# Local attention: the turned probabilities and the projected output in other PSUM banks, and the lower limit on the sums of squares on GpSimd

**Profile.** How to read it: one execution, slowest core, us unless ns; L and a number is a source line. 1 busy time by engine, 2 the same in 40 slices (tenths; PEclk the granted TensorE clock), 3 DMA queues, 4 the chain that set the end, 5 groups by cost and what they waited for, 6 DMA issues and landing times. The chain is left out here.

```text
span 3239.7 us, 51853 instructions
## 1 busy us (share of the span) xinstructions
PE 2844.2 (88%) x18128; PEld 1358.2 (42%) x18128; DVE 2311.4 (71%) x3159; ACT 1752.4 (54%) x3590; POOL 2070.9 (64%) x1562
## 2 busy tenths in 40 slices
PE   3899889889989577777768999999999999999698
PEld 2445445444544244445532333333333333333466
DVE  5776777677666277467557777777777777777587
ACT  3556656665665256446524555555555555555487
POOL 4788888888888455335424666666666666666332
PEclk8999999999999789889878999999999999999799
DMA  4000000000000211011000000000000000000000
GB/s 86 1 1 1 1 1 1 1 1 1 1 1 1 50 24 27 24 25 26 17 16 1 1 1 1 1 1 1 1 1 1 1 1 1 1 1 1 21 20 26
DMA packets 45811, 31.55 MB, mean 10 GB/s; under 512 B 24654, under 2 KB 38528, under 8 KB 45568
## 3 DMA queue, kind: packets, MB, share of 16 engines
q1 hardware_dynamic: 45568, 28.43, 3.8%
HBM read 17.94 MB, written 1.05 MB: 6 GB/s over the span
## 5 line engine op out<-in xcount | busy, mean ns | idle before, releaser
L1588 POOL TENSOR_TENSOR at_acc_pool<-at_acc_pool,at_pT 128x512 f32<-128x512 f32 x576 | 771.3, 1339 | 381.5 <-ACT at_pT L1461 362.2
L1461 ACT ACTIVATE at_pT<-ps 128x512 f32<-128x512 f32 x1024 | 556.2, 595 | 448.8 <-PE ps L1379 448.8
L627 POOL TENSOR_TENSOR at_acc<-at_acc,at_pT 128x512 f32<-128x512 f32 (+3 forms) x512 | 626.6, 1224 | 140.2 <-ACT at_pT L400 83.4
L1493 DVE TENSOR_REDUCE at_negm<-ps 128x1 f32<-128x2048 f32 x256 | 586.7, 2292 | 139.1 <-PE ps L1360 135.2
L1388 PE MATMUL ps<-at_pT,V 128*64 128x512 f32 x2048 | 495.9, 605 | 0.7 <-ACT at_pT L1461 0.7
L400 ACT ACTIVATE at_pT<-ps 128x512 f32<-128x512 f32 (+3 forms) x640 | 307.3, 533 | 244.5 <-PE ps L241 172.9
L499 DVE TENSOR_REDUCE at_negm<-ps 128x1 f32<-128x128 f32 (+15 forms) x256 | 325.4, 1281 | 102.7 <-PE ps L276 102.5
L1378 PE MATMUL ps<-at_q_hh,k_hl 128*128 128x512 f16 x1024 | 392.3, 383 | 0.6 <-ACT at_pT L1461 0.6
L1379 PE MATMUL ps<-at_q_ml,k_uh 128*128 128x512 f16 x1024 | 389.1, 380 | 0.0
L259 PE MATMUL ps<-at_pT,at_V 128*64 128x512 f32 (+3 forms) x1280 | 282.2, 544 | 0.6 <-ACT at_pT L400 0.6
L274 PE MATMUL ps<-at_k_hh,at_q_hl 128*128 128x512 f16 (+3 forms) x640 | 160.9, 350 | 83.2 <-DVE at_negm L499 82.0
(11 more groups left out here) (251 smaller groups left out, 5757.2 us busy)
## 6 DMA issues: line engine op xcount, KB each, us to landing
loc_vs<-loc_v SPq DMA_DIRECT2D x64, 128.0 KB, 2.3
moe_w<-L_ffn_w SPq DMA_DIRECT2D x16, 256.0 KB, 3.0
loc_wqkv<-L_ffn_wqkv SPq DMA_DIRECT2D x3, 768.0 KB, 5.3
wo<-L_attn_wo SPq DMA_DIRECT2D x2, 512.0 KB, 9.2
wq<-L_attn_Wq SPq DMA_DIRECT2D x2, 512.0 KB, 5.5
WoD<-L_attn_Wo SPq DMA_DIRECT2D x2, 512.0 KB, 6.0
out<-x SPq DMA_DIRECT2D x4, 256.0 KB, 2.3
loc_h<-xf SPq DMA_DIRECT2D x8, 127.0 KB
```

Of the source, the lines that this page charges most:

```text
L627: pool.tensor_tensor(mine[:, cols], first[:, cols], pT[(s + kt) % RING][:, cols], ALU.add).then_inc(added, 1)
L1461: nc.scalar.activation(pT[kt % RING][:], ps[:, ST + kt % 2, :], ACT.Exp).then_inc(probs_ready, 1)
L1493: nc.vector.tensor_reduce(negm[u % 2][:, m:m + 1], ps[:, MX:MX + 4, :].rearrange("p b n -> p (b n)"), AX_X, ALU.max, negate=True).then_inc ...
L1588: pool.tensor_tensor(mine[:], first[:], pT[b][:], ALU.add).then_inc(added["pool"], 1)
```

**Timings so far.**

| what | value |
|---|---|
| median of 3 runs | 3244.12 us (3239.31 to 3250.0) |
| the profiled execution, its own time | 3241.41 us |
| its span | 3239.7 us |
| mean granted TensorE clock | 0.954 |
| busy in the span: PE, DVE, ACT, POOL | 88%, 71%, 54%, 64% |

**Reference program.**

```python
h = shift_token(x)
q, k, v = split(h @ wqkv)
q = l2norm(q) * qs                 # t / clip(norm(t), 1e-12)
k = l2norm(k) * ksc
q, k = rotary_xpos(q, k)
o = local_attention(q, k, v)       # softmax over masked scores of two windows
x = x + o @ wo
h = layernorm(shift_token(x)) * lg + lb
a, g = split(h @ w1 + b1)
x = x + (a * gelu(g)) @ w2 + b2
```

**Patch.** The turned probabilities go to B_QT and B_KT in place of B_S and B_S + 1, and the projected output to B_V in place of B_QT, each with the waits that its new bank asks for. The lower limit on the sums of squares is an instruction of GpSimd, between its product L974 and its power L977.

```diff
 gpsimd
                         pool.wait_ge(ss_ready, i * NT + j + 1)
                         pool.tensor_tensor(sq[j % 2][:, :, :, half:HD], ...).then_inc(sinB_ready, 1)
+                        pool.tensor_scalar(ssc[j % 2][:], ss[j % 2][:], 1e-24, 0.0, ALU.max, ALU.add).then_inc(ssc_ready, 1)
                         pool.wait_ge(ssc_ready, i * NT + j + 1)
 tensor, q and k turned
                         if j >= 1:
                             pe.wait_ge(qT_out, i * NT + j)
-                        if j >= LAG_O - LAG_S + 1:
-                            pe.wait_ge(y_added, i * NT + j - (LAG_O - LAG_S))
 tensor, probabilities turned
                         pe.wait_ge(p_scaled, i * NT + j + 1)
-                        if tau - 1 - LAG_S < NT:
-                            pe.wait_ge(probs_ready, i * NT + tau - LAG_S)
+                        pe.wait_ge(qT_out, i * NT + min(tau - LAG_S, NT - 1) + 1)
                         for m in range(LH):
-                            mm = nc.tensor.transpose(ps[:, B_S + m // 4, ...], probs[j % RP][:, m, :], const["ident"][:])
+                            mm = nc.tensor.transpose(ps[:, B_QT + m // 4, ...], probs[j % RP][:, m, :], const["ident"][:])
 tensor, v
                             pe.wait_ge(v_out, i * NT + j)
+                        if j > LAG_O:
+                            pe.wait_ge(y_added, i * NT + j - LAG_O)
 tensor, scores
                         pe.wait_ge(qT_out, i * NT + j + 1)
-                        if tau - LAG_O >= 0:
-                            pe.wait_ge(pT_outA, i * NT + tau - LAG_O + 1)
-                            pe.wait_ge(pT_outB, i * NT + tau - LAG_O + 1)
 tensor, output projection
                         pe.wait_ge(o_out, i * NT + j + 1)
+                        pe.wait_ge(v_out, i * NT + min(tau, NT - 1) + 1)
+                        if j > 0:
+                            pe.wait_ge(y_added, i * NT + j)
-                            mm = nc.tensor.matmul(ps[:, B_QT, 0:C], oT[j % 2][:, k, :], wo[:, k, :], ...)
+                            mm = nc.tensor.matmul(ps[:, B_V, 0:C], oT[j % 2][:, k, :], wo[:, k, :], ...)
 tensor, feed-forward
-                            if u == 1:
+                            if u == 0:
                                 pe.wait_ge(y_added, i * NT + NT)
 scalar
-                        nc.scalar.activation(pT[j % 2][:, 0:4, :], ps[:, B_S, :]..., ACT.Copy).then_inc(pT_outA, 1)
+                        nc.scalar.activation(pT[j % 2][:, 0:4, :], ps[:, B_QT, :]..., ACT.Copy).then_inc(pT_outA, 1)
 vector
-                        nc.vector.tensor_copy(pT[j % 2][:, 4:8, :], ps[:, B_S + 1, :]...).then_inc(pT_outB, 1)
+                        nc.vector.tensor_copy(pT[j % 2][:, 4:8, :], ps[:, B_KT, :]...).then_inc(pT_outB, 1)
...
-                        nc.vector.tensor_scalar(ssc[j % 2][:], ss[j % 2][:], 1e-24, 0.0, ALU.max, ALU.add).then_inc(ssc_ready, 1)
...
-                        nc.vector.tensor_tensor(xf[:, j, :], ps[:, B_QT, 0:C], xf[:, j, :], ALU.add).then_inc(y_added, 1)
+                        nc.vector.tensor_tensor(xf[:, j, :], ps[:, B_V, 0:C], xf[:, j, :], ALU.add).then_inc(y_added, 1)
```

More of the change, by code:

```diff
@@ L1019, in _ @@
                         pe.wait_ge(p_scaled, i * NT + j + 1)
-                        if tau - 1 - LAG_S < NT:
-                            pe.wait_ge(probs_ready, i * NT + tau - LAG_S)
+                        pe.wait_ge(qT_out, i * NT + min(tau - LAG_S, NT - 1) + 1)
                         for m in range(LH):
-                            mm = nc.tensor.transpose(ps[:, B_S + m // 4, m % 4 * P:(m % 4 + 1) * P], probs[j % RP][:, m, :], const["ident"][:])
+                            mm = nc.tensor.transpose(ps[:, B_QT + m // 4, m % 4 * P:(m % 4 + 1) * P], probs[j % RP][:, m, :], const["ident"][:])
                         mm.then_inc(pT_turned, 1)
@@ L1079, in _ @@
                         pe.wait_ge(o_out, i * NT + j + 1)
+                        pe.wait_ge(v_out, i * NT + min(tau, NT - 1) + 1)
+                        if j > 0:
+                            pe.wait_ge(y_added, i * NT + j)
                         for k in range(INNER // P):
-                            mm = nc.tensor.matmul(ps[:, B_QT, 0:C], oT[j % 2][:, k, :], wo[:, k, :], start=(k == 0), stop=(k == INNER // P - 1))
+                            mm = nc.tensor.matmul(ps[:, B_V, 0:C], oT[j % 2][:, k, :], wo[:, k, :], start=(k == 0), stop=(k == INNER // P - 1))
                         mm.then_inc(y_ready, 1)
@@ L1132, in _ @@
                         act.wait_ge(pT_turned, i * NT + j + 1)
-                        nc.scalar.activation(pT[j % 2][:, 0:4, :], ps[:, B_S, :].rearrange("p (k n) -> p k n", n=P), ACT.Copy).then_inc(pT_outA, 1)
+                        nc.scalar.activation(pT[j % 2][:, 0:4, :], ps[:, B_QT, :].rearrange("p (k n) -> p k n", n=P), ACT.Copy).then_inc(pT_outA, 1)
                     j = tau
@@ L1239, in _ @@
                         dve.wait_ge(pT_turned, i * NT + j + 1)
-                        nc.vector.tensor_copy(pT[j % 2][:, 4:8, :], ps[:, B_S + 1, :].rearrange("p (k n) -> p k n", n=P)).then_inc(pT_outB, 1)
+                        nc.vector.tensor_copy(pT[j % 2][:, 4:8, :], ps[:, B_KT, :].rearrange("p (k n) -> p k n", n=P)).then_inc(pT_outB, 1)
                     j = tau
```

**Effect.** Slower: a run takes 0.85% more time than it did.

The changed kernel took 3269.22 us (median of 4 runs, 3265.55 to 3276.01), the kernel before 3242.60 us beside it: a ratio of 1.0085, with a 95% interval of 1.0062 to 1.0108. It is 27 us slower; 16 us faster was forecast. The profiled execution has a span of 3274.2 us.

The account below looks back on a forecast made before the run. No engine full; a ring through VectorE and ScalarE sets the 32 local steps. 1.1 us won and 0.25 lost, at 6 to 4, give 0.56 a step, 18 us, taken as 16: 3228 us, 8 in 10 between 3208 and 3250.

Parts of the forecast that it names:

- two kinds of step: Local attention steps: 6 of 10 where L1133 had already waited 1.51 us, the others where L1133 followed L1128 at once.
- the ring through ScalarE and VectorE: Local attention steps: row maxima, eight exponentials, evictions of q, k and turned probabilities, sums of squares, maxima again; 11.3 to 12.7 us.
- The limit is worth 0.95 us a step: Clamp L1258 ahead of the row maxima on VectorE: moving it to GpSimd was to win its 0.95 us each step.
- The new wait is 1.2 us and costs 0.25 us in the shorter steps: Turn L1023 between evictions L1128 and L1133: 1.2 us lost against 0.95 us won, 0.25 us lost a step.
- In the longer steps the new wait is no longer than the old one, 1.1 us won: Steps where L1133 had waited 1.51 us: new wait 1.2 to 1.4 us; 0.95 plus 0.1 to 0.3 us won.
- The way to the other side: All local steps lose 0.25 to 0.35 us, TensorE's head start buys nothing, turn at lower clock: 3255 us; slower, chance 0.12.
- TensorE's 2.7 us wait for the addition of the projected output (y_added) goes: TensorE's wait ahead of L1005, 2.7 us a step, was to go, so that TensorE starts the step earlier.
- The inverse roots have slack: Way to the inverse roots, lengthened by the clamp on GpSimd: about 1.4 us of slack was claimed.

**Why the prediction was wrong.**

The prediction was 3228 us, and the measured time 3269. It summed up two kinds of step, a longer one with 1.1 us won and a shorter one with 0.25 us lost. Both terms were wrong, and the main one was the limit: with what the limit was worth, 0.08 us in place of 0.95, the same sum gives some 10 us lost in place of 18 won (an estimate). The rest of the miss lies in the longer steps.

**The main cause of the measured outcome** is the bank of the turned probabilities. TensorE turns them (transposes them) into the banks that hold the turned q and k, so it has to wait until ScalarE has evicted those (L1128), which stands in ScalarE's order behind the eight exponentials of the step before. With this bank change alone the kernel took 3264.1 us against 3244.4, 20 us slower. ScalarE's idle time ahead of the eviction of the turned probabilities, which lies on the ring through ScalarE and VectorE that sets the length of a step, was 32.1 us in the stage before, 46.8 us with this change alone and 55.7 us with the whole change.

**"The limit is worth 0.95 us a step": failed, and it turned the sum.** The lower limit on the sums of squares was an instruction of 946 ns on VectorE with no idle time before it, and the prediction took its duration for its cost. It had started behind GpSimd's product of 128x512 and ended with it (1290.38 and 1290.36 us). With the limit moved alone, VectorE's next instruction, a product with both inputs in SBUF, met GpSimd's product in its place and took 1.47 us where it had taken 0.68; the kernel took 3244.6 us against 3244.4. With GpSimd's product cut to an eighth the limit on VectorE took 165 ns, of which 0.08 us delayed what followed. Of the 0.95 us, 0.07 to 0.08 were to be had, some 2 us in the whole kernel and not 30. The Trainium skill, "SBUF — State Buffer", section "SBUF: two separate sides", says that VectorE and GpSimd share one pair of ports, that VectorE in a two-port mode, or with two SBUF inputs against a GpSimd instruction that reads SBUF, takes part in an exclusive lock on it, and that whoever comes second is blocked for the whole instruction of the first. By that rule VectorE's product had to wait (and the limit before it, taken as in a two-port mode), and a copy from PSUM did not; the trace agrees with both (1.47 against 0.68 us for the product, and 0.69 us, as without GpSimd, for a copy from PSUM that started 0.40 us into a GpSimd product). By the same rule GpSimd's power, which reads SBUF, should have held VectorE's addition behind it, which has two SBUF inputs; there the trace does not agree, as that addition started with 1.50 us of the power left and took 1.21 us, no longer than a product of the same size beside an idle GpSimd (1.22 us), so the rule did not hold for every pair.

**"The new wait is 1.2 us and costs 0.25 us in the shorter steps": right in its mechanism, wrong in what was set against it.** In the shorter kind of step the eviction waited for a turn of 1.06 us and the two handovers between the engines, 1.25 us, as forecast, and the shortest steps went from 11.28 to 12.48 us: 1.2 us longer, not 0.25, since the limit gave nothing back.

**"In the longer steps the new wait is no longer than the old one, 1.1 us won": failed.** The old wait of 1.5 us came from TensorE's projections of q and k, which ran at a lower granted clock in those steps (0.72 in the mean from 1282 to 1286 us; 1.64 and 1.91 us in place of 1.02). With the projected output in another bank TensorE starts the step earlier, and this head start did remove that wait, but TensorE's idle time now lies directly ahead of the turn of the probabilities, 2.9 us a step, and in part of the steps the turn itself is at the lower clock: 1.30 or 1.94 us in place of 1.06, and ScalarE waits 1.48 or 2.12 us. The mean matmul of the turn went from 305 to 354 ns. So of the thirteen steps from the second to the fifteenth tile, four take 12.5 us and nine 12.6 to 13.4, where before six took 11.3 and seven 12.8. The way to the other side had been named (every step of the shorter kind, the turn at a lower clock), with 3255 us and a chance of 0.12 for slower; it was priced too low because it still counted 0.95 us a step for the limit.

**"TensorE's 2.7 us wait for the addition of the projected output (y_added) goes": right, and worth 20 us, had it been alone.** With only the projected output moved to the bank of v the kernel took 3224.2 us against 3244.4. The turn started 0.14 us after the last exponential and ran beside ScalarE's evictions. Put together with the probabilities' new bank that gain is gone: TensorE comes early and waits for ScalarE all the same. The parts do not add up: 20 us won and 20 us lost make 23 us lost.

**"The inverse roots have slack": held.** These are the sums that GpSimd raises to the power -0.5 behind the limit. GpSimd's limit took 0.71 us, not the small 0.2 us that was read off an addition, and VectorE's wait for the roots rose from 16.4 to 30.9 us in the stage; with the limit moved alone it rose just so, and the time did not change.

How much of the 27 us is the lower clock of the turn can be estimated. If all thirteen steps of a layer took 12.48 us, as those with the turn at the full clock do, the layer would be 4.9 us longer than before, 10 us in both; what its steps take beyond 12.48 us, which goes with the longer turn, is 5.2 us a layer, again 10 us. These are 20 of the 27 us. With the probabilities' bank moved alone the turn took 299 ns a matmul, no more than before, and the kernel lost 20 us by the wait. What decides in which steps the clock falls stays open; no run held it fixed.

**What to carry to other kernels.**

Before an instruction is moved off an engine, look at when it ended and what ended with it on the engine next door: a 128x16 operation of 0.95 us beside another of 128x512 whose end it shares is a wait, and here the wait passed to the next instruction. A buffer that is shared with another result is free only when that result's reader has come to it in its own order, here behind eight exponentials; a bank whose reader is done early, as here that of v for the projected output, lets the engines overlap. When a change has two halves, time each alone: here one was worth 20 us and the other cost as much.

**What the runs showed of the hardware.**

- VectorE's and GpSimd's products and limits on SBUF held each other up, both ways: VectorE's 128x512 product 0.68 us, and 1.47 us where it started 0.35 us into GpSimd's product of 1.26 us; its 128x16 limit 165 and 946 ns; GpSimd's 128x16 limit 289 ns, and 712 ns behind VectorE's product.
- GpSimd's power on 128x16 did not: VectorE's addition of 128x1024, both inputs in SBUF, started 1.77 us into its 3.27 us and took 1.21 us.
- VectorE's copy of 128x512 from PSUM took 0.69 us with and without a GpSimd product under way at its start.
- Cutting one GpSimd instruction of each step from 1.26 to 0.32 us took 42 us off the kernel, 1.3 us a step, more than the 0.94 us by which it was shorter.
- The eight turns of 128x128 took 1.06 us at the full clock, and 1.94 us where the granted clock was 0.58 in the mean over the 4 us around them, behind 3.05 us of idle TensorE. The same 3.05 us of idle time stood ahead of a turn of 1.30 us in another step.
